# Batch 0's output product, residual, norms and rounding moved inside batch 1's attention groups

### Which function is being tuned?

```python
x = _layernorm(x + attn(x))                       # 32 heads of 8, 8 key/value heads, rotary; out @ Wo.T + bo
x = _layernorm(x + xattn(x, ctx))                 # begins with a norm of its own and fp8 rounding:
    ln_out = _ln(x, ln_w, ln_b)
    q  = fp8_linear(ln_out, wq,  q_in_scale)      # also k, v and qx: four roundings of ln_out
    kvx = ctx @ w_kv_x.T                          # keys and values of the context, not rounded
    ...
x = _layernorm(x + ffn(x))                        # experts
```

### What does the change do?

Inside batch 1's groups, batch 0's transposes, output product and residual come one to two groups earlier. Its first norm, second norm, transpose and `affine` are placed in groups 4 to 7 of batch 1, through dictionaries keyed by (batch, group). On VectorE batch 0's `rounds` come right behind the groups, ahead of batch 1's normalisation (`end_a(0)`); on ScalarE batch 0's `highs` come ahead of the copy that batch 1's output product needs (`end_a`). The high parts of the first pair of context weights move from behind the groups into groups 6 and 7 of batch 0, and their low parts on GpSimd go ahead of batch 0's square roots.

```diff
--- before.py
+++ after.py
@@ -104,18 +104,18 @@
         def _(pool):
             A.gpsimd(pool)
             B.load_first(pool)
+            B.first_low(pool)
             L.gpsimd(pool, 0)
-            B.first_low(pool)
             L.gpsimd(pool, 1)
             B.gpsimd(pool, C.load_sel)
             C.gpsimd(pool)
 
         @block.scalar
         def _(act):
-            end_a = A.scalar(act, L.split_context, lambda act: B.split_pair(act, 0))
-            L.affine(act, 0)
+            end_a = A.scalar(act, L.split_context, {(0, 6): lambda act: B.split_high(act, 0, 0), (0, 7): lambda act: B.split_high(act, 0, 1),
+                                                    (1, 7): lambda act: L.affine(act, 0)})
+            L.highs(act, 0)
             end_a()
-            L.highs(act, 0)
             L.affine(act, 1)
             B.split_pair(act, 1)
             B.scalar(act, lambda act: L.highs(act, 1), C.split_first)
@@ -123,15 +123,14 @@
 
         @block.vector
         def _(dve):
-            end_a = A.vector(dve, L.set_up)
-            norm.moments(dve, stats, 0)
-            L.first_norm(dve, 0)
-            L.second_norm(dve, 0)
+            end_a = A.vector(dve, {(0, 7): L.set_up, (1, 4): lambda dve: norm.moments(dve, stats, 0),
+                                   (1, 5): lambda dve: L.first_norm(dve, 0), (1, 6): lambda dve: L.second_norm(dve, 0)})
+            L.rounds(dve, 0)
             end_a(0)
-            L.rounds(dve, 0)
+            L.lows(dve, 0, range(1))
             end_a(1)
             norm.moments(dve, stats, 1)
-            L.lows(dve, 0, range(2))
+            L.lows(dve, 0, range(1, 2))
             L.first_norm(dve, 1)
             L.lows(dve, 0, range(2, KINDS))
             L.second_norm(dve, 1)
@@ -140,8 +139,7 @@
 
         @block.tensor
         def _(pe):
-            end_a = A.tensor(pe)
-            L.tensor(pe, 0)
+            end_a = A.tensor(pe, {(1, 7): lambda pe: L.tensor(pe, 0)})
             end_a()
             B.tensor(pe, lambda pe: L.tensor(pe, 1), C.end_of_b)
             C.tensor(pe)
@@ -236,7 +234,7 @@
     rot_q = rot[:, 0:D].rearrange("p (j c) -> p j c", j=2 * G)
     rot_k = rot[:, D:HEADS * HD].rearrange("p (h c) -> p h c", h=2)
 
-    def scalar(act, meanwhile, at_end):
+    def scalar(act, meanwhile, inside):
         def stack_q():
 
             act.wait_ge(rotated, 1)
@@ -291,18 +289,19 @@
                     keep_qT(b + 1, n - 4)
                 if n == 2 and b >= 1:
                     keep_oT(b - 1)
-                if n == 5 and b >= 1:
-                    keep_aT(b - 1)
                 high(b, n)
                 if n < 6:
                     exps(b, n + 2)
                 elif b + 1 < NB:
                     exps(b + 1, n - 6)
+                if n == 3 and b >= 1:
+                    keep_aT(b - 1)
+                if (b, n) in inside:
+                    inside[b, n](act)
 
         first()
         for b in range(NB):
             step(b)
-        at_end(act)
         keep_oT(NB - 1)
 
         def end():
@@ -364,7 +363,7 @@
         pool.wait_ge(rest_loaded, 48)
         pool.tensor_tensor(xres[:], xres[:], ap_bcast(b_o[:], 1, NB), ALU.add).then_inc(biased, 1)
 
-    def vector(dve, meanwhile):
+    def vector(dve, inside):
         link = Chain(dve, a_dve).link
 
         def bias(b):
@@ -451,10 +450,12 @@
                 elif b + 1 < NB:
                     maxima(b + 1, n - 6)
                 low(b, n)
-                if n == 3 and b >= 1:
+                if n == 2 and b >= 1:
                     normalise(b - 1)
-                if n == 6 and b >= 1:
+                if n == 4 and b >= 1:
                     residual(b - 1)
+                if (b, n) in inside:
+                    inside[b, n](dve)
 
         def end(part):
             (normalise, residual)[part](NB - 1)
@@ -462,11 +463,9 @@
         first()
         for b in range(NB):
             step(b)
-            if b == 0:
-                meanwhile(dve)
         return end
 
-    def tensor(pe):
+    def tensor(pe, inside):
         def project(b):
             own = slice(b * T, (b + 1) * T)
             if b >= 2:
@@ -548,9 +547,15 @@
 
         def step(b):
             for n in range(8):
+                turn_p(b, n)
+                if n == 2 and b >= 1:
+                    turn_o(b - 1)
                 if n == 3 and b >= 1:
-                    turn_o(b - 1)
-                turn_p(b, n)
+                    turn_attn(b - 1)
+                if n == 4 and b >= 1:
+                    out_product(b - 1)
+                if (b, n) in inside:
+                    inside[b, n](pe)
                 if b >= 1:
                     for kv in WEIGH_NEXT.get(n, ()):
                         weigh(b - 1, kv)
@@ -558,10 +563,6 @@
                     weigh(b, kv)
                 if n in (2, 3, 4) and b + 1 < NB:
                     turn_stack(b + 1, n - 2)
-                if n == 4 and b >= 1:
-                    turn_attn(b - 1)
-                if n == 5 and b >= 1:
-                    out_product(b - 1)
                 if n < 5:
                     scores(b, n + 3)
                 elif b + 1 < NB:
...
```

More of the change, by code:

```diff
@@ L1169, in stage_b @@
     s = Stage()
-    s.load_first, s.load_rest, s.gpsimd, s.scalar, s.vector, s.tensor, s.split_pair, s.first_low, s.added, s.projected, s.halves = load_first, load_rest, gpsimd, scalar, vector, tensor, split_pair, first_low, y_used, f_ready, HALVES
+    s.load_first, s.load_rest, s.gpsimd, s.scalar, s.vector, s.tensor, s.split_pair, s.split_high, s.first_low, s.added, s.projected, s.halves = load_first, load_rest, gpsimd, scalar, vector, tensor, split_pair, split_high, first_low, y_used, f_ready, HALVES
     return s
```

### What does the profiler show before the change?

One profiled execution on the slowest core, in us unless ns is written; L12 is line 12 of the kernel. 1 busy time (PEld: TensorE's weight loads), 2 busy tenths in 40 slices (PEclk: granted clock), 3 DMA queues, 4 the chain that ended last, 5 costly groups with the idle time before them and its releaser, 6 DMA issues.

```text
span 308.2 us, 4908 instructions; the slowest of 8 cores (305.3 to 308.2 us)
## 1 busy us (share of the span) xinstructions
PE 241.9 (78%) x1550; PEld 207.1 (67%) x1550; DVE 211.2 (69%) x597; ACT 182.0 (59%) x506; POOL 160.4 (52%) x180
## 2 busy tenths in 40 slices
PE   2578988564789879879896724675988999999992
PEld 1257555252677758759685612575988999999991
DVE  0457886799657889898898888395455555555554
ACT  1158886245778778977779641163656566565630
POOL 3181001438446594864646135163777587888822
PEclk9956999859599999999999985586999999999998
DMA  7816300209770509413004002114354366662001
GB/s 112 212 56 206 69 1 0 68 6 267 221 263 1 204 5 338 157 51 69 2 0 68 3 25 77 53 58 116 125 163 125 97 195 187 172 180 75 0 0 35
DMA packets 11273, 31.31 MB, mean 102 GB/s; under 512 B 2544, under 2 KB 4464, under 8 KB 10608
## 3 DMA queue, kind: packets, MB, share of 16 engines
q1 hardware_dynamic: 9952, 20.00, 22.9%
q0 software_dynamic: 1296, 11.01, 12.0%
HBM read 32.84 MB, written 0.26 MB: 107 GB/s over the span
## 4 chain that ended last, share of the span: by engine, by line
PE 43%; DVE 30%; ACT 10%; POOL 8%; issue 4%; DMA 3%; SPq 1%; POOLq 0%; DVEq 0%; ACTq 0%
PE bank L1456 6%; PE bank L1458 6%; PE bank L1457 6%; ACT sb_probs L258 3%; PE bank L1473 3%; POOL sb_b_probs L821 3%; PE bank L1475 3%; PE bank L1474 3%; DVE sb_b_st L932 3%; DVE sb_b_magic L613 3%; DMA sb_ctxT<-ctxT 3%; PE bank L1095 3%; ACT sb_b_probs L892 2%; PE bank L1110 2%; PE bank L1465 2%
## 5 line engine op out<-in xcount | busy, mean ns | idle before, releaser
L1254 POOL TENSOR_TENSOR sb_e_wl<-sb_e_raw,sb_e_wh 128x768 fp32r<-128x768 f32 x40 | 74.3, 1861 | 33.1 <-ACT sb_e_wh L1274 33.1
L1456 PE MATMUL bank<-sb_x_h,sb_e_wh 128*128 128x256 f32 x160 | 46.8, 292 | 4.6 <-DVE sb_e_gated L1350 4.6
L1457 PE MATMUL bank<-sb_x_h,sb_e_wl 128*128 128x256 f32 x160 | 46.3, 289 | 0.0
L1458 PE MATMUL bank<-sb_x_l,sb_e_wh 128*128 128x256 f32 x160 | 46.1, 288 | 0.0
L1312 ACT ACTIVATE sb_e_hid_h<-bank 128x256 fp32r<-128x256 f32 x40 | 15.4, 385 | 34.3 <-DVE bank L1398 32.0
L1456 PEld LDWEIGHTS bank<-sb_x_h,sb_e_wh 128*128 128x128 f32 x160 | 31.7, 198 | 5.0 <-DVE sb_e_gated L1350 5.0
L1274 ACT ACTIVATE sb_e_wh<-sb_e_raw 128x768 fp32r<-128x768 f32 x40 | 33.7, 845 | 0.0
L1457 PEld LDWEIGHTS bank<-sb_x_h,sb_e_wl 128*128 128x128 f32 x160 | 31.7, 198 | 0.0
L1458 PEld LDWEIGHTS bank<-sb_x_l,sb_e_wh 128*128 128x128 f32 x160 | 31.7, 198 | 0.0
L821 POOL TENSOR_TENSOR sb_b_probs<-sb_b_probs,sb_b_precip 128x512 f32<-128x512 f32 x16 | 19.7, 1230 | 20.5 <-DVE sb_b_precip L955 20.5
L1400 DVE TENSOR_TENSOR sb_e_hid_l<-bank,sb_e_hid_h 128x256 fp32r<-128x256 f32 x40 | 17.0, 425 | 19.5 <-ACT sb_e_hid_h L1312 19.5
(11 more groups left out here) (189 smaller groups left out, 675.4 us busy)
## 6 DMA issues: line engine op xcount, KB each, us to landing
sb_e_raw<-w_tiles SPq DMA_DIRECT2D x40, 384.0 KB, 3.8
sb_w<-w_pairs POOLq DMA_DIRECT2D x4, 1536.0 KB, 8.0
sb_sel<-sel POOLq DMA_DIRECT2D x1, 2560.0 KB, 10.8
sb_wc_raw<-wc_pairs SPq DMA_DIRECT2D x4, 512.0 KB, 4.8
sb_wp<-wproj_pairs POOLq DMA_DIRECT2D x4, 512.0 KB, 7.7
sb_w_qkv<-w_qkvT SPq DMA_DIRECT2D x1, 384.0 KB, 4.9
sb_xT<-xT SPq DMA_DIRECT2D x1, 256.0 KB, 3.0
sb_w_o<-w_oT SPq DMA_DIRECT2D x1, 256.0 KB, 7.4
```

Source lines behind the costliest of these rows:

```text
L1254: pool.tensor_tensor(w_l[k][:], e.raw[t % RAWS][:], w_h[k][:].bitcast(F32), ALU.subtract).then_inc(w_ready, 1)
L1456: pe.matmul(bank[:, 0:NT], w_h[k][:, col], e.x_h[:, c, :], start=(c == 0), stop=False)
L1457: pe.matmul(bank[:, 0:NT], w_l[k][:, col], e.x_h[:, c, :], start=False, stop=False)
L1458: mm = pe.matmul(bank[:, 0:NT], w_h[k][:, col], e.x_l[:, c, :], start=False, stop=(c == KC - 1))
```

### What were the times without the change?

| | |
|---|---|
| time, median of 3 runs | 309.94 us (309.78 to 310.19) |
| time of the profiled execution | 310.08 us |
| its span on the slowest core, core 7 | 308.2 us (cores 305.3 to 308.2) |
| busy share of the span: TensorE, VectorE, ScalarE, GpSimd | 78%, 69%, 59%, 52% |
| batch 1's attention groups, 38.40 to 52.30 us: busy VectorE, ScalarE, GpSimd | 10.56, 11.76, 0.00 us of 13.90 |
| 52.30 to 62.50 us: busy TensorE, VectorE, ScalarE, GpSimd | 5.81, 7.39, 1.80, 4.09 us of 10.20 |
| granted TensorE clock, 38.40 to 52.30, 52.30 to 62.50 and 62.50 to 69.50 us | 1.00, 0.85, 0.50 of full |

### Faster or slower?

The kernel now needs 1.2% more time.

The changed kernel takes 313.99 us in the median against 310.02 us for the kernel before, run beside it; the ratio is 1.0123, 95% interval 1.0103 to 1.0142. It is slower by 1.2%. One of its four executions, of 323.81 us, in which the cores of a die ran disturbed, is left out of the ratio; the median of the other three is 313.85 us.

A forecast was written before the change was run, and what follows sets the result against it. No engine was taken as full; a serial chain from batch 1's attention through batch 0's norms and rounding bounds it. Rounding ends 4.75 us sooner, 4.2 us is lost again, net 0.5 us: 309.4 us, range 307.4 to 311.2.

The forecast's parts named there:

- Attention ends 1.3 us later: Batch 1's groups: work placed inside them delays attention's end by 1.3 us, so batch 0's rounding starts near 53.6 us.
- The idle 1.62 us ahead of ScalarE's exponentials swallows the splits: ScalarE between the batches: 1.62 us idle ahead of its exponentials absorbs most of 1.1 us of weight splitting.
- About 2 us of VectorE's inserted work fits into the groups: VectorE inside batch 1's groups: about 2 us of added work, part of the price behind attention's 1.3 us delay.
- The wait behind attention goes away: Between attention's last low part and batch 0's rounding: the wait from 52.34 to 58.32 us leaves the chain; rounding ends 4.75 us sooner.
- Most of it is handed back: Behind batch 0's rounding: batch 1's rounding starts 11.3 us after it ends, instead of 7.1; 4.2 us lost.
- The later stages shift unchanged: Stages after batch 1's rounding: they move with the net 0.5 us gain and are otherwise unchanged.
- The way to the other side: Attention: VectorE's inserted work delays the last maxima and GpSimd's splitting slows VectorE; attention ends 3 us late, time 311.1 us.

### Why was the prediction wrong?

The forecast was 309.4 us, half a microsecond faster; the kernel took 313.99 us against 310.02, 1.2% slower. The main cause: what was placed inside the groups makes attention 3.62 us longer (32.94 to 36.56 us from the first exponentials to the last low part, median of the cores), and the 5.2 us by which batch 0's rounding then ends nearer to attention's end give back only 0.43 us, because batch 1's rounding comes 16.65 us behind attention instead of 17.08. Four things make the lengthening. The splits of the context weights in batch 0's last groups, run alone on the kernel before, make 1.45 us (time up 0.29%). The earlier output product and residual, run alone, make 0.3 us on cores that keep full clock, and the norms inside the groups 0.6 us on such cores (33.85 us with the splits taken out, 33.25 us with the product and residual alone). The rest, 1.3 us in the median, comes with the lower clock: the one core at full clock took 35.29 us, the core at the lowest clock 37.37. With the earlier product and residual alone the clock also fell, on six of eight cores, and the median there was 2.17 us longer (time up 0.38%); that this and the 1.45 us add up to just 3.62 us is chance, since the median depends on how many cores fell.

- **Attention ends 1.3 us later: this step failed.** It ended 4.1 us later on the profiled core, whose attention had begun 0.36 us earlier. Three things were wrong or missing.
  - *The idle 1.62 us ahead of ScalarE's exponentials swallows the splits.* It is not room: it is a wait for VectorE, whose set-up stands ahead of the maxima. A split ahead of the last high part pushed that set-up back, GpSimd's low part beside it stretched one small product from 0.17 to 0.98 us, and the idle time became 2.00 us. With the splits taken out of the groups the product was at 0.17 us, the idle time at 1.61 us, and the ratio fell from 1.0123 to 1.0059.
  - *About 2 us of VectorE's inserted work fits into the groups.* Its place mattered: the residual now stands ahead of the last maxima, so group 7's exponentials came 2.74 us after group 6's instead of 1.75 on a core at full clock; most of that came back behind them, since the residual had stood there before. The second norm now stands ahead of the last low part, and its transpose ahead of batch 1's weighing in TensorE's queue, where TensorE waits 1.43 us for it.
  - *No term for the clock.* Seven of eight cores fell, to a mean between 0.51 and 0.83 of full over 45 to 52 us, where the kernel before had 1.00; batch 0's output product took 2.07 instead of 1.13 us, and the gap grew to 3.85 us in the median. With the earlier product and residual alone, two cores at full clock lost 0.3 us and the others up to 2.7 us.
- **The wait behind attention goes away: right in kind, 0.8 us too large.** The forecast let batch 0's rounding start with attention's end. It started 0.78 us behind the last low part, since the transpose and `affine` end only then, and it ended 4.90 instead of 10.12 us behind attention.
- **Most of it is handed back: right, 4.8 us instead of 4.2.** Batch 1's rounding starts 11.75 us behind the end of batch 0's instead of 6.96. Part of the difference is again the clock, with batch 1's output product at 2.07 instead of 1.46 us. That the size came out near is in part luck, for the reason given, the order of the copy and the high parts, does not hold. With that order alone put back, batch 1's rounding came 16.67 us behind attention, and the ratio was 1.0111. From the copy of batch 1's weighed values to its rounding it takes 13.3 us in either order (14.0 in the kernel before): batch 1's own normalisation, output product and two norms lie on this way, and where batch 0's rounding stands in it changes little.
- **The later stages shift unchanged: right.** From batch 1's rounding to the end it was 238.2 us against 238.4.
- The way to the other side that was named, inserted work on VectorE and the splitting beside it, was the one that came, though without the clock and without TensorE's wait for the second norm; it had been given 3 us of attention and 311.1 us.

With the measured terms the sum is 3.62 - 5.22 + 4.79 - 0.25 = 2.9 us for the median core; the profiled slowest core gained 3.4 us of span. The times of the two parts alone make 0.67% of the 1.23%. The mean span of the eight cores, over the executions that the ratios count, tells more: 306.94 us before (40 executions), 309.55 us changed, 307.85 us with the splits alone and 308.20 us with the earlier product and residual alone, so the two make 2.2 of 2.6 us, and the norms' 0.6 us of attention can account for the other 0.4. What is left, 0.8 us, is the slowest core: it stood 2.4 us above the mean of the eight in the changed kernel and 1.6 us before. With three executions of the changed kernel, in which this distance was 1.9 to 2.9 us, chance is not excluded there. Taking the splits out and placing product and norms one group later closed the gap (1.84 us) and still took 1.0080: the norms then stood ahead of the last low part, TensorE waited 2.7 to 2.9 us for batch 0's second norm ahead of batch 1's weighing, and on the profiled core that weighing ran at a clock of 0.72. So no placement tried here shows that the norms inside the groups pay.

### What carries over to other kernels?

Idle time on an engine is room only if what ends it does not depend on what you put in: follow the wait to its releaser (here ScalarE's idle 1.62 us was VectorE's set-up) before you fill it. When two batches follow each other through the same engines, shortening the first one's wait is worth little until the second one's chain, from the same point to the same stage, is shorter as well (here 0.43 of 5.2 us came through); price that chain first. Work of the first batch that is put ahead of the second's in an engine's queue also brings its own waits there (here 1.43 us of TensorE for a norm). Reordering that lets TensorE stand more often can cost more through its clock than through the order (here 0.3 us at full clock, and up to 2.7 us where it fell), so read the granted clock of the stretch on all cores, and give the forecast a term for its fall wherever the new order makes TensorE wait more.

### What did the runs show of the hardware?

- TensorE's clock fell in a stretch without any long pause. On core 7 of the changed kernel its longest waits from 38.40 to 45.46 us were 0.97 us for the copy of the weighed values and 0.94 us for the normalised ones, where the longest of the kernel before, in the same stretch, were 0.52 and 0.59 us for exponentials; core 7 was busy 4.29 of 7.00 us at a clock of 0.97 (before 5.62 at 1.00), and then ran at 0.53. But core 6, with the same waits (0.98 and 0.94 us) and busy 4.27 us in the same part of its attention, kept 1.00. What tips one core and not the other is open. The Trainium skill, page "TensorE: Matmul & The Clock Gate", section "What's actually happening", says that the gate follows how busy the engine has lately been, and knows two levels; the two levels and the fall after a less busy stretch agree with these rows, while these rows do not explain the difference between the cores.
- Beside one GpSimd instruction of 1.29 us on operands in SBUF, an instruction of VectorE with eight elements per partition took 0.98 us instead of 0.17, and that was in the chain of waits; with the splits taken out it took 0.17 us again.
